# A transformer layer on 8 cores: x tiles 0 to 3 ahead of all value weights, exchanged work banks, 14 unread matmuls

### Which function is being tuned?

```python
def reference(x, wq, wk, wv, wo, w_gate, w_up, w_down):   # x: (4, 2048, 2048) f32
    def attn(x):                      # 16 heads of 128, causal
        q, k, v = (split_heads(x @ w.T) for w in (wq, wk, wv))
        scores = einsum('bhqd,bhkd->bhqk', q, k) / sqrt(128)
        scores = where(causal, scores, finfo.min)
        out = einsum('bhqk,bhkd->bhqd', softmax(scores), v)
        return merge_heads(out) @ wo.T
    def ffn(x):                       # hidden 8192
        return einsum('bsh,dh->bsd', silu(x @ w_gate.T) * (x @ w_up.T), w_down)
    x = x + attn(layernorm(x))        # layernorm without scale and shift, eps 1e-5
    return x + ffn(layernorm(x))
```

### Which lines change?

x tiles 0 to 3 are loaded by SyncE with no wait (tiles 1 and 2 were GpSimd's); GpSimd starts the value weights only when x tile 2 has landed; x tile 4 waits for the second weight piece, x tile 5 for the third. All of the first four tiles are multiplied in halves. VectorE and ScalarE follow in that order. 14 matmuls of 512 columns, whose results nobody reads, stand in front of and behind the turn of tile 2. Work item n uses bank 7 - n % 2 in place of 6 + n % 2, and the first query product stands ahead of the wait for all value results (`v_vp` 56).

```diff
--- before.py
+++ after.py
@@ -352,7 +352,6 @@
         k.d_eye = sem("d_eye")
         k.d_msk = sem("d_msk")
         k.d_x = sems("d_x", 5)
-        k.d_xs = sems("d_xs", 2)
         k.d_wva = sems("d_wva", 8)
         k.d_wq = sem("d_wq")
         k.d_wk = sem("d_wk")
@@ -514,14 +513,26 @@
         mm.then_inc(k.p_va[g], 1)
 
     pe.wait_ge(k.d_eye, 16)
-    for n in range(3):
-        turn(n)
-        v_pair(n, 0)
+    def keep_busy(count):
+        for _ in range(count):
+            pe.matmul(bank(k, 3), eye[:, :], h1[:, 0:4, 0:128], start=True, stop=True)
+
+    turn(0)
+    turn(1)
+    pe.wait_ge(k.a_t, 4)
+    keep_busy(8)
+    turn(2)
+    keep_busy(6)
+    v_pair(0, 0)
+    turn(3)
+    for t in range(1, 4):
+        v_pair(t, 0)
     v_pair(0, 1)
     v_pair(1, 1)
-    turn(3)
+    turn(4)
     v_pair(2, 1)
-    for n in range(4, NKT):
+    v_pair(3, 1)
+    for n in range(5, NKT):
         turn(n)
         v_tile(n - 1, 0)
     v_tile(15, 0)
@@ -574,7 +585,7 @@
     def work_bank(n):
         if n >= 2:
             pe.wait_ge(k.c_w[n % 2], n // 2)
-        return 6 + n % 2
+        return 7 - n % 2
 
     def q_chunk(h, c):
         n = n_q(h, c)
@@ -657,8 +668,8 @@
             k_chunk(h + 1, at - 4)
 
     pe.wait_ge(k.a_t, 64)
+    q_chunk(0, 0)
     pe.wait_ge(k.v_vp, 56)
-    q_chunk(0, 0)
     q_chunk(0, 1)
     for c in range(3):
         k_chunk(0, c)
@@ -833,10 +844,7 @@
         dve.bn_aggr(col(C_MV + 2 * (n % 2), 2), col(C_ST + 24 * (n % 2), 24)).then_inc(k.v_st, 1)
 
     def stats(n):
-        if n in (1, 2):
-            dve.wait_ge(k.d_xs[n - 1], 16)
-        else:
-            dve.wait_ge(k.d_x[n % 5], 16 * (n // 5 + (0 if n % 5 in (1, 2) else 1)))
+        dve.wait_ge(k.d_x[n % 5], 16 * (n // 5 + 1))
         for q in range(4):
             dve.bn_stats(col(C_ST + 24 * (n % 2) + 6 * q, 6),
                          sb["xt%d" % (n % 5)][:, q * 512:(q + 1) * 512]).then_inc(k.v_st, 1)
@@ -854,11 +862,15 @@
         dve.wait_ge(k.p_va[1], t + 1)
         dve.tensor_copy(sb["v"][:, 4:8, t * 128:(t + 1) * 128], bank(k, t % 4)).then_inc(k.v_va, 1)
 
+    stats(0)
     for n in range(3):
-        stats(n)
+        stats(n + 1)
         norm(n)
-    stats(3)
-    for n in range(3, NKT):
+    norm(3)
+    stats(4)
+    norm(4)
+    stats(5)
+    for n in range(5, NKT):
         if n + 1 < NKT:
             stats(n + 1)
         norm(n)
@@ -956,7 +968,7 @@
         n = n_k(h, c)
         dve.wait_ge(k.p_w[n % 2], n // 2 + 1)
         dve.tensor_copy(sb["k%d" % (h % 2)][:, c * 512:(c + 1) * 512],
-                        bank(k, 6 + n % 2)).then_inc(k.c_w[n % 2], 1)
+                        bank(k, 7 - n % 2)).then_inc(k.c_w[n % 2], 1)
 
     def row_max(h, i):
         g = 8 * h + i
@@ -983,7 +995,7 @@
         dve.wait_ge(k.p_w[n % 2], n // 2 + 1)
         if half == 0:
             dve.wait_ge(k.d_xr[pos % 3], 16 * (pos // 3 + 1))
-        dve.tensor_add(sb["x2a"][:, pos, half * 512:(half + 1) * 512], bank(k, 6 + n % 2),
+        dve.tensor_add(sb["x2a"][:, pos, half * 512:(half + 1) * 512], bank(k, 7 - n % 2),
                        sb["xr%d" % (pos % 3)][:, half * 512:(half + 1) * 512]).then_inc(k.c_w[n % 2], 1)
 
     for c in range(3):
@@ -1246,17 +1258,22 @@
 
     act.wait_ge(k.v_eps, 1)
     act.activation(col(C_WARM), col(C_EPS), AF.Ln).then_inc(k.a_warm, 1)
+    deviation(0)
     for n in range(3):
-        deviation(n)
+        deviation(n + 1)
         turn_copies(n)
-    deviation(3)
-    for n in range(3, NKT):
+    turn_copies(3)
+    deviation(4)
+    turn_copies(4)
+    deviation(5)
+    for t in range(4):
+        v_tile_copy(t)
+    for n in range(5, NKT):
         if n + 1 < NKT:
             deviation(n + 1)
         turn_copies(n)
-        if n == 3:
-            v_tile_copy(0)
-        v_tile_copy(n - 2)
+        if n > 5:
+            v_tile_copy(n - 2)
     v_tile_copy(14)
     v_tile_copy(15)
 
@@ -1273,12 +1290,12 @@
     def q_copy(h, c):
         n = n_q(h, c)
         act.wait_ge(k.p_w[n % 2], n // 2 + 1)
-        act.mul(sb["q%d" % (h % 2)][:, c * 512:(c + 1) * 512], bank(k, 6 + n % 2), -ISQ).then_inc(k.c_w[n % 2], 1)
+        act.mul(sb["q%d" % (h % 2)][:, c * 512:(c + 1) * 512], bank(k, 7 - n % 2), -ISQ).then_inc(k.c_w[n % 2], 1)
 
     def o_copy(h, half):
         n = n_o(h, half)
         act.wait_ge(k.p_w[n % 2], n // 2 + 1)
-        act.copy(o_at(k, h, half), bank(k, 6 + n % 2)).then_inc(k.c_w[n % 2], 1)
+        act.copy(o_at(k, h, half), bank(k, 7 - n % 2)).then_inc(k.c_w[n % 2], 1)
 
     def exp(h, i):
         g = 8 * h + i
@@ -1349,9 +1366,9 @@
 
 def sp_program(sp, k):
     sb = k.sb
-    for n in [0] + list(range(3, NKT)):
-        if n == 3:
-            sp.wait_ge(k.d_wva[2], 16)
+    for n in range(NKT):
+        if n in (4, 5):
+            sp.wait_ge(k.d_wva[n - 3], 16)
         if n >= 5:
             sp.wait_ge(k.v_norm, n - 4)
         sp.dma_start(out=sb["xt%d" % (n % 5)][:, :],
@@ -1476,9 +1493,8 @@
             pool.dma_start(out=sb["wva0"][:, 8 * cc:8 * cc + 8, 256 * p:256 * p + 256],
                            in_=k.wva[p, cc, :, :, :]).then_inc(k.d_wva[2 * p + cc], 16)
 
+    pool.wait_ge(k.d_x[2], 16)
     wva_load(0)
-    for n in (1, 2):
-        pool.dma_start(out=sb["xt%d" % n][:, :], in_=k.xkv[n * 128:(n + 1) * 128, :]).then_inc(k.d_xs[n - 1], 16)
     wva_load(1)
     pool.wait_ge(k.v_norm, 11)
     for cc in range(4):
```

### What does the profiler show before the change?

The page is one execution under the profiler, slowest core; times in us unless marked ns, Lnnn a source line. Parts: engine busy times, 40 slices in busy tenths (PEclk is TensorE's granted clock), DMA queues, the critical chain, the costliest instruction groups (busy, mean ns, idle before and its releaser), DMA issues.

```text
span 2019.9 us, 27537 instructions; the slowest of 8 cores (2001.8 to 2019.9 us)
## 1 busy us (share of the span) xinstructions
PE 1967.4 (97%) x9696; PEld 934.3 (46%) x9696; DVE 1242.3 (62%) x1620; ACT 438.3 (22%) x721; POOL 253.2 (13%) x478
## 2 busy tenths in 40 slices
PE   5999999999998999999999999999899999999999
PEld 3544445555554554444444444444344444444444
DVE  5636657777776755765656656655445555547564
ACT  3600024444443420111111111100111211110100
POOL 0100000000000011111111111111111111211110
PEclk9999999999999999999999999999899999999999
DMA  9920049899999979688888556888666655659873
GB/s 251 216 47 1 11 74 124 130 134 130 124 147 113 136 147 183 116 128 131 134 134 154 84 88 130 173 180 171 155 91 88 90 87 84 86 87 212 172 153 84
DMA packets 320341, 251.47 MB, mean 124 GB/s; under 512 B 244432, under 2 KB 248656, under 8 KB 317264
## 3 DMA queue, kind: packets, MB, share of 16 engines
q0 software_dynamic: 71840, 144.73, 46.4%
q1 hardware_dynamic: 248368, 104.99, 25.8%
HBM read 313.62 MB, written 28.31 MB: 169 GB/s over the span
## 4 chain that ended last, share of the span: by engine, by line
PE 91%; DMA 5%; DVE 1%; SPq 1%; issue 1%; POOL 0%; ACT 0%; DVEq 0%; POOLq 0%; ACTq 0%
PE psA L744 32%; PE psB L744 16%; PE psW L599 10%; PE psW L744 8%; PE psW L589 5%; PE psA L512 5%; PE psA L533 3%; PE psW L633 3%; PE psA L618 2%; DMA pt<-p 2%; PE psB L533 1%; PE psW L709 1%; PE psA L709 1%; SPq L1372 1%; DMA wva<-wva_t 1%; DMA r<-x2t 1%
## 5 line engine op out<-in xcount | busy, mean ns | idle before, releaser
L1155 DVE TENSOR_TENSOR psB<-m,psA 128x1024 f32<-128x1024 f32 x94 | 115.5, 1229 | 306.5 <-PE psA L744 306.5
L744 PE MATMUL psA<-h,s 128*128 128x512 bf16 x992 | 226.8, 382 | 9.3 <-DVE r L1176 9.3
L599 PE MATMUL psW<-h,wk 128*128 128x512 bf16 x1024 | 230.2, 379 | 0.0
L744 PE MATMUL psB<-t,a 128*128 128x512 bf16 x816 | 186.4, 379 | 0.0
L744 PE MATMUL psA<-h,a 128*128 128x512 bf16 x752 | 170.0, 379 | 0.0
L744 PEld LDWEIGHTS psA<-h,s 128*128 128x128 bf16 x992 | 97.6, 98 | 128.6 <-issue 13.3
L1289 ACT ACTIVATE p<-psA,stats 128x1280 bf16<-128x1280 f32 (+1 forms) x64 | 105.4, 1647 | 230.9 <-DVE stats L970 230.9
L599 PEld LDWEIGHTS psW<-h,wk 128*128 128x128 bf16 x1024 | 100.2, 98 | 117.7 <-issue 0.2
L1145 DVE TENSOR_TENSOR psW<-m,psA 128x512 f32<-128x512 f32 x94 | 65.4, 696 | 140.8 <-PE psA L744 138.7
L1345 ACT COPY m<-psW 128x512 f32<-128x512 f32 x94 | 55.1, 587 | 417.6 <-DVE r L1184 164.8
L744 PE MATMUL psW<-t,s 128*128 128x512 bf16 x560 | 133.6, 379 | 1.1 <-DVE psW L1145 1.1
(11 more groups left out here) (190 smaller groups left out, 2602.5 us busy)
## 6 DMA issues: line engine op xcount, KB each, us to landing
a<-wg_t POOLq DMA_DIRECT2D x124, 256.0 KB, 6.6
a<-wd_t POOLq DMA_DIRECT2D x96, 256.0 KB, 7.6
a<-wu_t POOLq DMA_DIRECT2D x64, 256.0 KB, 6.6
r<-x2t SPq DMA_DIRECT2D x16, 1024.0 KB, 10.4
xt<-xkv SPq DMA_DIRECT2D x14, 1024.0 KB, 6.5
wk<-wk_t POOLq DMA_DIRECT2D x16, 512.0 KB, 7.3
xr<-xkv POOLq DMA_DIRECT2D x16, 512.0 KB, 6.3
x2t<-piece SPq DMA_DIRECT2D x128, 64.0 KB, 5.9
```

Source lines behind the costliest of these rows:

```text
L599: mm = pe.matmul(bank(k, b), sb["wk"][:, cc, :], h1[:, cc, c * 512:(c + 1) * 512], start=(cc == 0), stop=(cc == NKT - 1))
L744: mm = pe.matmul(bank(k, b), left[:, c, :], right(c), start=(c == 0 and not more), stop=(c == 7), skip_group_check=more)
L1155: dve.tensor_tensor(k.psB[:, :], twice, cross, AOP.add).then_inc(k.v_post, 1)
```

### How fast was the old version?

| | |
|---|---|
| time, median of 3 runs | 2024.59 us (2023.37 to 2026.02) |
| span of the profiled execution, slowest core | 2019.9 us (cores 2001.8 to 2019.9) |
| TensorE matmul busy | 1967.4 us, 97% |
| VectorE busy | 1242.3 us, 62% |
| ScalarE busy | 438.3 us, 22% |
| GpSimd busy | 253.2 us, 13% |
| chain that ended last | TensorE 91%, DMA 5%, VectorE 1%, SyncE's queue 1%, issue 1% |
| TensorE idle in the first 300 us, ended by VectorE's norm | 21.1 us in 4 waits |

### What happened to the run time?

New time over old: 1.0046, so close to no change.

The changed kernel is slower: 1.0046 times the kernel before, 95% interval 1.0031 to 1.0061, thus about 2034 us against 2024.6. I had forecast 2018.9 us. A "+-" behind a mean is its standard error.

A forecast was written before the change was run, and what follows sets the result against it. The bound was taken to be when TensorE's unbroken run begins, plus one wait at the entry to the query work. 2024.6 - 4.0 (start) - 1.7 (work banks) = 2018.9 us, range 2015.5 to 2022.3.

The forecast's parts named there:

- TensorE's own work: At the start, eight half products and six turns: done by about 43 us, so not binding.
- The link that was taken for the last one: At the start, x tile 6, whose statistics precede tile 5's norm: landed by 42.7 us, taken as 41.
- strongest rival: At the start, weight pieces sharing rings with tiles 4 to 6 come late: about 2027 us; chance of slower 0.06.
- 4.0 us earlier: At the start, tile 5's transpose begins at 45.4 us instead of 49.34.
- The exchange of the work banks: At the entry to the query work, the first query product's 1.72 us wait disappears: 1.7 us on the path.
- The 14 unread matmuls at no cost: At the start, extra matmuls fall where TensorE waits for pieces: counted 0, at worst 6 us inside that gap.
- The gain stays: After the start, TensorE's order and amount of work are as before, so the 4.0 us gained there is kept.

### Why was the prediction wrong?

The main cause: in the new order, x tiles 4 to 6 on SyncE's queue pass the last value-weight piece on GpSimd's. Alone, the pieces' queue moved 0.53 MB in 3.4 us; beside x it moved 0.16 MB in 12 us. On the slowest core the last piece lands at 44 us instead of 28. TensorE waits for it (8.9 to 12.3 us on the eight cores), and some 9 us of its work stand behind it, so its unbroken run, counted from the first whole product of x tile 4, starts 6.2 us later on the average core (57.0 against 50.8 us). With tiles 4 and 5 started only when all pieces had landed, that piece took 13.4 to 16.2 us from its request in place of 25.9 to 30.4, and 4.2 of the 6.2 us came back; the other 2 did not, as tile 4 then came late itself.

- The step that failed: the prediction said that TensorE's own work, eight half products and six turns, would be done by about 43 us and not bind. It was done at 52.9 us on the slowest core. The prediction gave no time at which the last piece would land. With the 9 us of work behind it (44.2 to 53.2 us), 43 us would have needed the piece by about 34 us, an estimate; it came at 44.1. Which queue yields when both are full was not asked. The link that was taken for the last one, x tile 6, came nearly as forecast: VectorE began its statistics at 43.49 us on that core without waiting for it, so it was in by then, where 41, at most 42.7, had been reckoned.
- The prediction put this outcome down as its strongest rival, with the pieces late, the products of the second halves running to 53 us and 2027 us in all. The products did end at 53 us on the slowest core. The 2027 us were too low (about 2034 measured), and all ways to a slower kernel together had a chance of 6%.
- The term was "4.0 us earlier"; it measured 6.2 us later. What mattered was not when the last of a set of transfers lands but how much work hangs on whichever is last. A tile of x has its statistics, norm and turn behind it; the last piece had one and a half half products, a turn and two more half products.
- That delaying the request for the weights was the root, which I then believed, fell for the most part: with GpSimd's wait removed the pieces were asked for at 1.6 to 4.3 us and the last still landed at 42.3 to 46.1 us, 2.6 us earlier on average, and the kernel was 1.0042 times the one before (1.0014 to 1.0071).
- The exchange of the work banks was predicted right where it acts, 1.7 us: the 1.72 us wait is gone, and the stretch from tile 4's product to the first query product is 202.3 us with the exchange and 204.2 without, in all eight kernels traced. Alone it made cores 4 to 7 end earlier by more than that (mean 2007.7 +- 0.9 against 2012.1 +- 1.1 us); the rest is not explained. With the new start alone they ended later (2019.3 +- 0.6).
- The 14 unread matmuls at no cost was right: without them tile 4's product starts at 56.9 us against 57.0.
- "The gain stays", and by it that a loss stays the same, was not true of the size. Up to the query work the change lost 4.3 us; the mean span lost 8.7 and the measured time 9. The trace puts 3.7 us of the rest in TensorE's waits for the attention's probabilities, which are transposed by DMA (6.9 against 3.2 us per core, up to 13.5), most of them behind three loads that GpSimd makes together near 574 us. On the slowest core they are the larger part: 2.0 us behind at the query work, 6.0 us more in these waits. With these loads made one by one, and the late start left in, the waits between 565 and 625 us were gone and the time was 0.9995 times that of before (0.998 to 1.001). Whether the late start makes these waits longer stays open. In 21 of 28 pairs of neighbouring cores the one that started later waited longer, but the slowest core had started first of all eight, and a kernel with the new start alone, just as late, waited 4.4 us. How much the kernel before would gain from the same spreading wasn't tried.

### What carries over to other kernels?

Before reordering loads at a start, write down for each transfer its queue, and for the one that lands last how much engine work hangs on it. Here a gate on the early items of the other queue was worth more than an early request: 4.2 us against 2.6 at the product of tile 4. Here, too, casting loads in packets of 0.5 KB on one queue were passed by plain loads in packets of 6.5 KB on another, so what must land first may need the other queue held back until it has. And the bank exchange, which takes two reads off TensorE's path, was worth its wait at the place where it acts (1.9 us against 1.7): such changes are best judged apart from the risky ones they come with.

### What did the runs show that I had not expected?

- Two queues that were both full did not share evenly. Four pieces of 1 MB (0.5 MB as written), asked for at the very start, took 42 us from the first request beside seven tiles of x. Asked for behind three tiles, the last took 13.4 to 16.2 us from its request with no tiles behind it, against 25.9 to 30.4 with them.
- Neighbouring cores were not late alike: with tiles 4 and 5 started only behind the last piece, one core of each pair started tile 4's product at 50.2 to 50.5 us and the other at 55.1 to 55.4. The Trainium skill, "HBM Reference", opens by saying that the memory is shared between pairs of cores; the pairs here are 0/1, 2/3, 4/5 and 6/7, which agrees with it. No run here tells the memory from anything else that a pair may share.
- A wait of 9 us cost more than itself: with TensorE idle from 35.3 us, the granted clock was 0.57 in 40.0 to 44.2 us and 0.58 in the 3.8 us behind it, that is, mostly at the lower of its two levels, 1.2 of 2.4 GHz, and 24 matmuls took 4.33 us in place of 2.9. Near 600 us the same happened on this core, with 0.50 from 595 to 605 us, over the end of a 9.8 us wait for probabilities, a short run of matmuls and a 3.4 us wait:

```profile
595.00:600.00 5.00, 1.43 (x7) 1.04 (x8) 0.00 (x0) 0.00 (x0) 0.00 (x0) 0.50 1.35 77
600.00:605.00 5.00, 1.57 (x10) 1.00 (x8) 0.00 (x0) 0.00 (x0) 0.00 (x0) 0.50 1.27 61
605.00:610.00 5.00, 5.00 (x23) 2.40 (x22) 2.28 (x4) 1.56 (x2) 0.00 (x0) 0.78 1.38 101
```
